# A two-layer graph network on one core: a carve-out of 32 KB for GpSimd's descriptors, and three tables that move to make room

## The chip, the cores and the metric

The kernel runs on one core of a Trainium2 chip. The metric is the device time of the whole program in microseconds, as a median of runs; less is better. A core has TensorE (PE; its weight loads are shown apart as PEld), VectorE (DVE), ScalarE (ACT), GpSimd (POOL) and SyncE (SP), 16 DMA engines, and the on-chip memory SBUF of 128 partitions. Transfers issued by SP and ACT go over one kind of queue ("hardware_dynamic" in the profile), those issued by GpSimd over another ("software_dynamic"); GpSimd issues all gathers.

## What is computed

The graph has 12500 nodes of 64 features and 200000 edges sorted by target (dst). Two layers follow each other, each behind a layer norm and a ReLU, each added to x:

```
h = relu(layernorm(x));  x = x + L0(h)      # attention over a node's edges, softmax, weighted sum, elu
h = relu(layernorm(x));  x = x + L1(h)      # edge MLP, segment sum, node MLP

L0:  h = h @ W; e = leaky_relu((h@a1)[src] + (h@a2)[dst]); softmax over the edges of one dst
     out[n] = sum over its edges of attention * h[src]
L1:  z = concat(h[src], edge_attr) @ W1a; batch norm over all edges; relu; @ W2a; segment sum by dst
     concat(h, sums) @ W1b; batch norm over all nodes; relu; @ W2b
```

## The kernel before

Everything is in one launch, in six blocks that a barrier of all engines separates. Each block holds one queue of instructions for each engine, written out by hand, with semaphores between them; nothing is reordered by a scheduler.

**The stages.** (1) Up to 64 us: x is loaded and normed, h @ W goes to a table in HBM (node_table, 65 floats a row). (2) The attention stage, 64 to 2229 us. (3) A short stage to 2381 us: carries between partitions are mended, the last row of each node is gathered from att_sums, and h1_table is written (the trace calls it h_table). (4) The edge MLP's first stage, 2381 to 4439 us. (5) The scan stage, to 5010 us: batch norm, ReLU and a running sum over edges on VectorE. (6) The node MLP, to 5214 us.

**Chunks.** The edges are cut in 98 chunks of 2048, that is 16 for each of 128 partitions (J = 16). In stages 2 and 4 GpSimd fetches the source node's row for each edge: `gather` (L254 to L256) is one indirect DMA for 128 rows, so a chunk is 16 gathers and a stage 1568. Two buffers alternate; a turn of the loop does both, so 32 gathers. Before a chunk GpSimd waits for its indices (idx_ready, copied by ACT) and for its buffer to be free: in stage 2 for VectorE's sums of two chunks before (s_sums), in stage 4 for TensorE's transposes of two chunks before (s_t). Its queue holds nothing else there.

**Stage 2.** VectorE splits each target number in two digits, dst = dst_hi * 98 + dst_lo, once at the start (L577 to L580), into two bf16 tables. `hot` (L564 to L571) makes one-hot rows of a chunk's digits by two comparisons of count_to with the tables, both in SBUF (L569: 128x2048 and 128x1568 elements). TensorE looks the target's score up with them, VectorE picks it (L596), adds the source's score, and runs the softmax sums along the edges (L606 to L625). `same` says whether an edge has the target of the edge before it: as a penalty (pen) in the running maximum, and as same_bf, written to HBM as same_row, for stage 5. After the first turn seg_mask, seg_len and row_no prepare the carry between partitions.

**Stage 4.** For each chunk SP loads the edge's own features (edge_attr, 256-byte rows) beside the gathered ones, TensorE transposes (L982) and multiplies, ACT copies, and SP stores z (z_store) and the rows of even edges (mlp_rows).

**Stage 5.** SP loads z back and one row of same_row into go_on; TensorE spreads it over the partitions (L1167); VectorE scans (L1211); GpSimd stores the sums with direct DMAs (L1223), 98 of them of 1024 rows each.

**Memory.** Every tile has a fixed place in SBUF for the whole program. [...] big is the largest tile (12544 floats a partition) and is reused by each stage.

Of the kernel before, what the change touches and what calls it, by code (L numbers as in the profile page):

```python
# [61 lines left out]
def build(  # L62
# [33 lines left out]
    f32, bf16, i32 = mybir.dt.float32, mybir.dt.bfloat16, mybir.dt.int32  # L96
    ALU, ACT, AX = mybir.AluOpType, mybir.ActivationFunctionType, mybir.AxisListType

    P = 128
# [3 lines left out]
    J = 16  # L103
    CE = P * J
    C = -(-E // CE)
    L = C * J
# [3 lines left out]
    NC = -(-N // P)  # L110
    NP = P * NC
# [5 lines left out]
    PAD_HI = 200  # L117
# [10 lines left out]
    with ctx:  # L128
        def sb(name, shape, dt=f32):
            return ctx.enter_context(nc.sbuf_tensor(name, shape, dt))  # L130

        def sem(name):
            return ctx.enter_context(nc.semaphore(name))

        def sems(name):
            return [sem(f"{name}{b}") for b in range(2)]
# [38 lines left out]
        src_t = sb("src_t", [P, L + 2 * J], i32)  # L175
        dst_i = sb("dst_i", [P, L], i32)
        dst_f = sb("dst_f", [P, L])
        prev_i = sb("prev_i", [P, 1], i32)
        prev_f = sb("prev_f", [P, 1])
        same = sb("same", [P, L])  # L180
        same_bf = sb("same_bf", [P, L], bf16)
        pen = sb("pen", [P, L])
        dst_hi = sb("dst_hi", [P, L + 2 * J], bf16)
        dst_lo = sb("dst_lo", [P, L + 2 * J], bf16)
        run_max = sb("run_max", [P, L + 1])
# [33 lines left out]
        big = sb("big", [P, NP])  # L219
        work = sb("work", [P, 10 * G * P + 2 * G * WR + 12 * NG])  # L220
        bank = [ctx.enter_context(nc.psum_tensor(f"bank{k}", [P, B], f32)) for k in range(8)]

        dve_steps = Steps(sem("s_dve"))

        def V(ins):

            dve_steps.link(nc.vector, ins)
# [19 lines left out]
        def by_run(flat):  # L247
            return flat.rearrange("(p l) -> p l", l=L)
# [12 lines left out]
        s_pads = sem("s_pads")  # L261
        s_const = sem("s_const")
        s_dst, s_src, s_x = sem("s_dst"), sem("s_src"), sems("s_x")
        s_w, s_wts = sem("s_w"), sem("s_wts")
        s_zero = sem("s_zero")
        s_dsts = sem("s_dsts")
        s_same = sem("s_same")
# [25 lines left out]
        with nc.Block() as blk:  # L293
            @blk.sync
            def _(sp):
# [10 lines left out]
                for lo, hi in CUTS:  # L306
                    sp.dma_start(dst_i[lo:hi, :], by_run(dst[0:(P - 1) * L])[lo:hi, :]).then_inc(s_dst, 16)
# [70 lines left out]
            def _(act):  # L378
# [52 lines left out]
                nc.scalar.copy(dst_f[:, :], dst_i[:, :]).then_inc(s_dsts, 1)  # L431
                act.wait_ge(s_dsts, 1)
                nc.scalar.activation(dst_i[:, :], dst_f[:, :], ACT.Copy, scale=1.0 / NC).then_inc(s_dsts, 1)
                act.wait_ge(s_dsts, 2)
                nc.scalar.copy(pen[:, :], dst_i[:, :]).then_inc(s_dsts, 1)
            @blk.vector
            def _(dve):
                nc.vector.memset(x_sb[96:P, NFULL:NC, :], 0.0).then_inc(s_pads, 1)
                for tile, v in [(dst_i[96:P, FULL:L], PAD_DST), (prev_i[:, :], -1), (b2a_pad[:, :], 0.0), (w_ext[:, :, :], 0.0), (src_t[96:P, FULL:L], NP - 1),
                                (src_t[:, L:L + 2 * J], NP - 1), (run_max[:, :], 0.0)]:  # L440
                    nc.vector.memset(tile, v)
                nc.vector.memset(same[:, 0:1], 0.0).then_inc(s_pads, 1)
                nc.vector.memset(ends_i[:, :], 0)
                nc.vector.memset(counts[:, :], 0.0)
                nc.vector.memset(dst_hi[:, L:L + 2 * J], PAD_HI)
                nc.vector.memset(dst_lo[:, L:L + 2 * J], 0.0)
# [76 lines left out]
        with nc.Block() as blk:  # L523
# [41 lines left out]
            def _(dve):  # L565
# [9 lines left out]
                dve.wait_ge(s_dsts, 3)  # L575
                nc.vector.tensor_scalar(diag[:, 0, :], ident[:, :], dst_f[:, L - 1:L], None, ALU.mult).then_inc(s_diag, 1)
# [6 lines left out]

                V(nc.vector.tensor_tensor(same[:, 1:L], dst_f[:, 1:L], dst_f[:, 0:L - 1], ALU.is_equal))
# [48 lines left out]

                V(nc.vector.tensor_scalar(seg_mask, dst_f[:, :], dst_f[:, 0:1], None, ALU.is_equal))
# [256 lines left out]
        go_on = [tile[0:1, 0:CE // 2].bitcast(bf16) for tile in (same, pen)]  # L891
# [34 lines left out]
        scale, shift = norm[:, 4:5], norm[:, 5:6]  # L926
# [496 lines left out]
```

## Time and profile before

| | us |
|---|---|
| median of 3 runs | 5224.59 (5219.54 to 5231.43) |
| span of the profiled execution | 5214.5 |
| median of the runs less that span | 10.1 |
| GpSimd busy | 3426.2 (66%) |
| VectorE busy | 2506.7 (48%) |
| TensorE busy, matmuls | 2373.8 (46%) |
| ScalarE busy | 1349.8 (26%) |
| moved by DMA | 549.10 MB, 105 GB/s |

The profile does not give the profiled execution's own time apart from its span, which runs from the first to the last instruction; what lies around it is taken from the runs. "Busy" leaves out waiting and issuing. In the timeline each row has its start, its duration, the engine, the line, the operation with output and inputs, and in brackets how long the engine was idle before it and what ended that; "issue" there means that it waited for nothing that the profile shows. [...]

### The profile page before, as it was taken

To read this page: it belongs to the slowest core of one execution; us is meant where nothing else is said; L and a number is where in the kernel's file an instruction comes from. 1 tells how busy PE (TensorE), PEld (TensorE's weight loads), DVE (VectorE), ACT (ScalarE), POOL (GpSimd) and SP (SyncE) were. 2 spreads that over 40 slices of the span, in tenths; PEclk is the share of its full clock that TensorE was granted. 3 is DMA by queue.
4 is the path that set the end of the run, shared out by engine and by line. 5 is a ranking of instruction groups with operands and counts; after the bars stand their busy time and mean duration, and the time that the engine had idled before them with its cause. 6 is when DMAs were issued, how large, how long until landed. Compare 5 with 4: busy or idle time off the path is not lost. (4 is left out here: it accounts for less than half of the span.)

```text
span 5214.5 us, 48662 instructions
## 1 busy us (share of the span) xinstructions
PE 2373.8 (46%) x12038; PEld 1695.0 (33%) x12038; DVE 2506.7 (48%) x7242; ACT 1349.8 (26%) x2141; POOL 3426.2 (66%) x3445
## 2 busy tenths in 40 slices
PE   4334333334334433302444444444444444777757
PEld 3333333333333333301223323323223223222225
DVE  6666666666666666653111111111111112888864
ACT  3111111111110111112223223223223323666633
POOL 4777777777777777766777777777777775111153
PEclk8666666666666666656777777777777777555557
DMA  3111111111111111123544544454454454888842
GB/s 87 45 50 49 49 49 49 49 49 49 50 49 49 49 49 49 50 50 86 133 127 122 132 128 122 132 129 122 127 133 122 131 130 119 274 269 273 270 142 69
DMA packets 512846, 549.10 MB, mean 105 GB/s; under 512 B 291872, under 2 KB 392674, under 8 KB 500158
## 3 DMA queue, kind: packets, MB, share of 16 engines
q1 hardware_dynamic: 390158, 377.50, 23.8%
q0 software_dynamic: 122368, 171.39, 15.0%
q14 instruction: 11, 0.09, 0.0%
q8 instruction: 5, 0.08, 0.0%
q10 hardware_dynamic: 304, 0.03, 0.0%
HBM read 280.05 MB, written 268.62 MB: 105 GB/s over the span
## 5 line engine op out<-in xcount | busy, mean ns | idle before, releaser
L255 POOL DMA_INDIRECT work<-node_table,idx x1568 | 1652.1, 1054 | 561.1 <-issue 499.9
L255 POOL DMA_INDIRECT big<-h_table,idx x1568 | 1482.6, 946 | 552.8 <-issue 525.1
L672 PE MATMUL bank<-tgt_n,big 128*128 128x98 f32 x3136 | 626.0, 391 | 868.9 <-ACT big L552 868.9
L1076 DVE COPY work<-bank 128x512 f32<-128x512 f32 x196 | 126.2, 685 | 1651.1 <-PE bank L995 1651.1
L982 PE MATMUL bank<-ident,big 128*128 128x128 f32 x1568 | 327.9, 364 | 1266.2 <-DMA big<-h_table,idx 1266.2
L672 PEld LDWEIGHTS bank<-tgt_n,big 128*128 128x128 f32 x3136 | 609.5, 303 | 889.2 <-ACT big L552 889.2
L982 PEld LDWEIGHTS bank<-ident,big 128*128 128x128 f32 x1568 | 274.2, 196 | 1443.7 <-DMA big<-h_table,idx 730.4
L1029 ACT COPY big<-bank 128x512 f32<-128x512 f32 x392 | 236.8, 604 | 1191.7 <-PE bank L982 1186.4
L1211 DVE TENSOR_TENSOR_SCAN big<-bank,big 128x512 f32<-128x512 f32 x392 | 502.9, 1283 | 67.3 <-DVE big L1211 58.9
L558 ACT ACTIVATE expo<-expd 128x32 f32<-128x32 f32 x98 | 22.4, 229 | 1914.0 <-DVE expd L613 1914.0
L988 PE MATMUL bank<-big,w1a 128*128 128x512 f32 x784 | 497.9, 722 | 0.0
L625 DVE SCALAR_TENSOR_TENSOR work<-work,expo 128x65 f32<-128x65 f32 x1568 | 450.0, 287 | 55.7
L1034 ACT COPY big<-bank 128x512 f32<-128x512 f32 x392 | 402.1, 1026 | 231.6 <-PE bank L988 231.6
L1223 POOL DMA_DIRECT2D mlp_rows<-work x98 | 86.9, 887 | 518.5 <-ACT work L1155 489.6
L1179 PE MATMUL bank<-ident,big 128*128 128x128 f32 x784 | 274.9, 453 | 117.6 <-DVE big L1211 117.6
L606 DVE TENSOR_TENSOR score<-work,tgt_e 128x16 f32<-128x16 f32 x98 | 18.6, 189 | 640.1 <-DMA work<-node_table,idx 640.1
L666 PE MATMUL bank<-big 128*128 128x98 bf16 x1568 | 130.3, 262 | 418.7 <-DVE counts L600 418.7
L596 DVE CUSTOM_DVE_ANT_0 big<-bank,big 128x98 f32<-128x98 f32 x1568 | 289.3, 255 | 32.8 <-DVE work L625 27.1
L1145 ACT ACTIVATE big<-big,norm 128x512 f32<-128x512 f32 x392 | 287.0, 805 | 3.4 <-PEq L928 2.5
L995 PEld LDWEIGHTS bank<-w1a,big 128*128 128x128 f32 x1568 | 228.1, 197 | 93.7 <-issue 93.7
L666 PEld LDWEIGHTS bank<-big 128*128 128x128 bf16 x1568 | 110.4, 128 | 435.3 <-DVE counts L600 435.3
L995 PE MATMUL bank<-w1a,big 128*128 128x128 f32 x1568 | 243.3, 279 | 0.0
(217 smaller groups left out, 3007.7 us busy)
## 6 DMA issues: line engine op xcount, KB each, us to landing
z_store<-big SPq DMA_DIRECT2D x98, 1024.0 KB, 4.2
big<-z_store SPq DMA_DIRECT2D x196, 512.0 KB, 5.5
att_sums<-work SPq DMA_DIRECT2D x98, 528.0 KB, 3.1
mlp_rows<-work SPq DMA_DIRECT2D x98, 512.0 KB, 6.3
mlp_rows<-work POOLq DMA_DIRECT2D x98, 512.0 KB, 5.4
big<-in_edge_attr_dram SPq DMA_DIRECT2D x97, 512.0 KB
work<-node_table,idx POOLq DMA_INDIRECT x1568, 2.4
big<-h_table,idx POOLq DMA_INDIRECT x1568
```

What stands on the lines that cost most here:

```text
L255: nc.gpsimd.indirect_dma_start(tile, None, table_, bass.IndirectOffsetOnAxis(ap=idx[b][:, i:i + 1], axis=0)).then_inc(signal, 16)
L596: last = nc.vector.tensor_tensor_reduce(picked[:, j, :], scores_of(j), hot_lo[b][:, j, :], 1.0, 0.0, ALU.mult, ALU.add, accum_out=tgt_e[b] ...
L625: ins = nc.vector.scalar_tensor_tensor(sums[b][:, j, 0:WR], last, expo[b][:, 0, j:j + 1], rows[b][:, j, :], ALU.mult, ALU.add)
L666: last = nc.tensor.matmul(bank[6][:, 0:NC], hot_hi[b][:, j, :], hot_lo[b][:, j, :], start=j == 0, stop=j == J - 1)
L672: last = nc.tensor.matmul(scores_of(j), hot_t[:, j * P:(j + 1) * P], tgt_n[:, :], start=True, stop=True)
L982: last = nc.tensor.transpose(bank[q % 2][:, k * P:(k + 1) * P], edge_in[b][:, 4 * q + k, :], ident[:, :])
L988: nc.tensor.matmul(bank[2 + q][:, :], w1a[:, :], edge_t[b][:, q * B:(q + 1) * B], start=True, stop=True).then_inc(s_z[b], 1)
L995: last = nc.tensor.matmul(bank[6 + q // 2][:, k * P:(k + 1) * P], edge_t[b][:, j * P:(j + 1) * P], w1a[:, :], start=True, stop=True)
L1034: nc.scalar.copy(z_sb[b].rearrange("f (p j) -> f j p", j=J)[:, 4 * q:4 * q + 4, :], bank[2 + q][:, :].rearrange("f (j p) -> f j p", p=P)). ...
L1145: nc.scalar.activation(z_act[b][:, q * B:(q + 1) * B], z_in[b][:, q * B:(q + 1) * B], ACT.Relu, bias=shift, scale=scale).then_inc(s_r[b], 1)
L1179: last = nc.tensor.transpose(bank[4 + b * QO + q][:, k * P:(k + 1) * P], odd, ident[:, :])
L1211: nc.vector.tensor_tensor_scan(z_sum[b][:, q * B:(q + 1) * B], bank[q][:, :], z_act[b][:, q * B:(q + 1) * B], last, ALU.mult, ALU.add).the ...
```

## The change

The program is built with a carve-out of 32768 bytes a partition for GpSimd's descriptors, where the default is 16384. To make room, three tiles go: the two digit tables (dst_hi, dst_lo) become the two halves of dst_i, which grows by 2 J columns, and same becomes the last 1568 columns of big, which the digits' remainder (rest) and seg_mask use too. What shares memory is put in order: the tables' padding is set after ACT has read dst_i, same[:, 0] is set after rest was last read, seg_mask waits until same was read (s_same), and go_on of stage 5 takes the first row of dst_f in the place of same's.

```
-        dst_i = sb("dst_i", [P, L], i32)
+        dst_i = sb("dst_i", [P, L + 2 * J], i32)
...
-        same = sb("same", [P, L])
...
-        dst_hi = sb("dst_hi", [P, L + 2 * J], bf16)
-        dst_lo = sb("dst_lo", [P, L + 2 * J], bf16)
...
+        dst_hi = dst_i[:, 0:(L + 2 * J) // 2].bitcast(bf16)
+        dst_lo = dst_i[:, (L + 2 * J) // 2:L + 2 * J].bitcast(bf16)
+        same = big[:, NP - L:NP]
...
-                                (src_t[:, L:L + 2 * J], NP - 1), (run_max[:, :], 0.0)]:
+                                (src_t[:, L:L + 2 * J], NP - 1)]:
                     nc.vector.memset(tile, v)
-                nc.vector.memset(same[:, 0:1], 0.0).then_inc(s_pads, 1)
+                nc.vector.memset(run_max[:, :], 0.0).then_inc(s_pads, 1)
                 nc.vector.memset(ends_i[:, :], 0)
                 nc.vector.memset(counts[:, :], 0.0)
-                nc.vector.memset(dst_hi[:, L:L + 2 * J], PAD_HI)
-                nc.vector.memset(dst_lo[:, L:L + 2 * J], 0.0)
...
                 dve.wait_ge(s_dsts, 3)
+                nc.vector.memset(dst_hi[:, L:L + 2 * J], PAD_HI)
+                nc.vector.memset(dst_lo[:, L:L + 2 * J], 0.0)
...
                 hot(0, 0)
 
+                V(nc.vector.memset(same[:, 0:1], 0.0))
                 V(nc.vector.tensor_tensor(same[:, 1:L], dst_f[:, 1:L], dst_f[:, 0:L - 1], ALU.is_equal))
...
+                dve.wait_ge(s_same, 3)
                 V(nc.vector.tensor_scalar(seg_mask, dst_f[:, :], dst_f[:, 0:1], None, ALU.is_equal))
...
-        go_on = [tile[0:1, 0:CE // 2].bitcast(bf16) for tile in (same, pen)]
+        go_on = [tile[0:1, 0:CE // 2].bitcast(bf16) for tile in (dst_f, pen)]
...
-    nc = _bacc.Bacc("TRN2", target_bir_lowering=False, num_devices=1)
+    nc = _bacc.Bacc("TRN2", target_bir_lowering=False, num_devices=1, dynamic_dma_scratch_size=32768)
```

Where dst_i is loaded and converted it is now dst_i[:, 0:L]. The queues of GpSimd, TensorE, ACT and SP hold the same instructions in the same order. VectorE's differs in three places. The first is the program's start, before x has come; before:

```order
8 L441 MEMSET run_max 128x1569
9 L442 MEMSET same 128x1
10 L443 MEMSET ends_i 128x112
11 L444 MEMSET counts 128x98
12 L445 MEMSET dst_hi 128x32
13 L446 MEMSET dst_lo 128x16
14 L448 CAST part<-part_i 128x1 [waits s_const]
```

The three memsets of same, dst_hi and dst_lo are gone from there; ends_i and counts stay, and the cast to part follows on them. The second place is VectorE's start in stage 2, behind the barrier; after the change (big is here same, dst_i the digit tables):

```order
46 L575 MEMSET dst_i 128x32 [waits s_dsts]
47 L576 MEMSET dst_i 128x16
48 L577 TENSOR_SCALAR diag<-ident,dst_f 128x128
49 L578 SCALAR_TENSOR_TENSOR big<-pen,dst_f 128x1568
50 L579 SCALAR_TENSOR_TENSOR pen<-big,pen 128x1568 [waits s_dve]
51 L580 SCALAR_TENSOR_TENSOR dst_i<-big,pen 128x1568 [waits s_dve]
52 L581 SCALAR_TENSOR_TENSOR dst_i<-dst_i,dst_f 128x1568 [waits s_dve]
53 L568 TENSOR_TENSOR big<-count_to,dst_i 128x2048 [waits s_dve]
54 L568 TENSOR_TENSOR big<-count_to,dst_i 128x1568
55 L585 MEMSET big 128x1
56 L586 TENSOR_TENSOR big<-dst_f 128x1567 [waits s_dve]
```

The three memsets stand here now, two ahead of everything and one ahead of same; before, L576 was the first there, and same followed on the comparisons without a wait. The third place is behind the first turn of the loop:

```order
152 L627 SCALAR_TENSOR_TENSOR work<-work,expo 128x65 [waits s_dve] x16
153 L637 TENSOR_SCALAR big<-dst_f 128x1568 [waits s_same,s_sums1]
154 L638 TENSOR_REDUCE fix<-big 128x1 [waits s_dve]
155 L639 SCALAR_TENSOR_TENSOR fix<-part,fix 128x1 [waits s_dve]
```

Only the wait for s_same is new.

## Rows read from the trace of the kernel before

**Rows 1.** Page, busy us of each engine (share of the span) xinstructions
```profile
PE 2373.8 (46%) x12038; PEld 1695.0 (33%) x12038; DVE 2506.7 (48%) x7242; ACT 1349.8 (26%) x2141; POOL 3426.2 (66%) x3445
```

**Rows 2.** Windows: stretch, length, busy by engine (PE, PEld, DVE, ACT, POOL), clock, DMA share, GB/s
```profile
64.00:2229.00 2165.00, 846.33 (x6278) 808.55 (x6277) 1393.77 (x5893) 222.25 (x396) 1652.08 (x1568) 0.63 0.19 49
...
2381.00:4439.00 2058.00, 918.25 (x3938) 614.55 (x3938) 386.36 (x620) 617.60 (x893) 1482.63 (x1568) 0.73 0.48 126
4439.00:5010.00 571.00, 447.19 (x1161) 145.71 (x1160) 496.50 (x387) 379.59 (x581) 86.89 (x98) 0.50 0.85 266
```

**Rows 3.** Waits of GpSimd: instruction <- what it waited for: us, times, longest
```profile
POOL work L255 <- issue: 555.0, 1748, 2.1
POOL big L255 <- issue: 525.1, 1534, 6.1
...
POOL mlp_rows L1223 <- issue: 28.9, 6, 4.8
```

**Rows 4.** Timeline, attention stage, around a long wait of GpSimd: start, duration, instruction [idle]
```profile
222.48 0.94 POOL L255 DMA_INDIRECT work<-node_table,idx  x1 [0.30 <-issue]
...
224.98 2.28 DVE L569 TENSOR_TENSOR big<-count_to,dst_hi 128x2048 bf16<-128x2048 bf16 x1
...
225.43 2.66 POOL L255 DMA_INDIRECT work<-node_table,idx  x1 [2.00 <-issue]
...
228.39 1.39 POOL L255 DMA_INDIRECT work<-node_table,idx  x1 [0.30 <-issue]
...
246.33 0.94 POOL L255 DMA_INDIRECT work<-node_table,idx  x1 [0.30 <-issue]
...
2067.82 2.64 POOL L255 DMA_INDIRECT work<-node_table,idx  x1 [1.96 <-issue]
```

**Rows 5.** Timeline, edge MLP's first stage, GpSimd
```profile
2504.77 0.94 POOL L255 DMA_INDIRECT big<-h_table,idx  x1 [0.31 <-issue]
...
2524.73 0.94 POOL L255 DMA_INDIRECT big<-h_table,idx  x1 [0.30 <-issue]
2530.43 0.94 POOL L255 DMA_INDIRECT big<-h_table,idx  x1 [4.75 <-issue]
...
2549.15 0.94 POOL L255 DMA_INDIRECT big<-h_table,idx  x1 [0.31 <-issue]
...
2935.97 0.94 POOL L255 DMA_INDIRECT big<-h_table,idx  x1 [0.30 <-issue]
...
2963.01 0.94 POOL L255 DMA_INDIRECT big<-h_table,idx  x1 [6.12 <-issue]
...
4261.18 0.94 POOL L255 DMA_INDIRECT big<-h_table,idx  x1 [4.10 <-issue]
```

**Rows 6.** Page, DMA issues: last number is median us from issue to landing
```profile
work<-node_table,idx POOLq DMA_INDIRECT x1568, 2.4
```

**Rows 7.** Timeline, edge MLP's first stage, TensorE's first work on a chunk
```profile
2528.76 1.54 PE L982 MATMUL bank<-ident,big 128*128 128x128 f32 x6 [11.07 <-DMA big<-h_table,idx]
...
2550.31 1.97 PE L982 MATMUL bank<-ident,big 128*128 128x128 f32 x8 [12.22 <-DMA big<-h_table,idx]
...
2941.45 1.96 PE L982 MATMUL bank<-ident,big 128*128 128x128 f32 x8 [10.99 <-DMA big<-h_table,idx]
...
2961.25 1.97 PE L982 MATMUL bank<-ident,big 128*128 128x128 f32 x8 [10.31 <-DMA big<-h_table,idx]
```

**Rows 8.** Timeline, attention stage, a chunk without a long wait, GpSimd
```profile
1016.77 1.98 POOL L255 DMA_INDIRECT work<-node_table,idx  x1 [0.30 <-issue]
1019.05 1.40 POOL L255 DMA_INDIRECT work<-node_table,idx  x1 [0.30 <-issue]
...
1038.25 1.98 POOL L255 DMA_INDIRECT work<-node_table,idx  x1 [0.30 <-issue]
```

**Rows 9.** Windows of 2 us around the wait of 2530.43, columns as in rows 2
```profile
2525.00:2527.00 2.00, 0.00 (x0) 0.00 (x0) 0.00 (x0) 0.00 (x0) 0.68 (x1) 0.50 1.31 260
...
2529.00:2531.00 2.00, 2.00 (x9) 1.78 (x9) 0.00 (x0) 0.93 (x3) 0.57 (x1) 0.50 0.00 0
```

More of the change, by code:

```diff
@@ L306, in _ @@
                 for lo, hi in CUTS:
-                    sp.dma_start(dst_i[lo:hi, :], by_run(dst[0:(P - 1) * L])[lo:hi, :]).then_inc(s_dst, 16)
+                    sp.dma_start(dst_i[lo:hi, 0:L], by_run(dst[0:(P - 1) * L])[lo:hi, :]).then_inc(s_dst, 16)
                 sp.dma_start(dst_i[P - 1:P, 0:FULL],
@@ L430, in _ @@
                 act.wait_ge(s_dst, 64)
-                nc.scalar.copy(dst_f[:, :], dst_i[:, :]).then_inc(s_dsts, 1)
+                nc.scalar.copy(dst_f[:, :], dst_i[:, 0:L]).then_inc(s_dsts, 1)
                 act.wait_ge(s_dsts, 1)
-                nc.scalar.activation(dst_i[:, :], dst_f[:, :], ACT.Copy, scale=1.0 / NC).then_inc(s_dsts, 1)
+                nc.scalar.activation(dst_i[:, 0:L], dst_f[:, :], ACT.Copy, scale=1.0 / NC).then_inc(s_dsts, 1)
                 act.wait_ge(s_dsts, 2)
-                nc.scalar.copy(pen[:, :], dst_i[:, :]).then_inc(s_dsts, 1)
+                nc.scalar.copy(pen[:, :], dst_i[:, 0:L]).then_inc(s_dsts, 1)
             @blk.vector
```

## The prediction

> **What bounds the kernel now.** I read the engines' busy times and the stages first, then who waited for whom on GpSimd, then single stretches of the timeline. GpSimd is busy longest, 3426.2 us of 5214.5 [rows 1], and two stages hold nearly all of it: the attention stage (64 to 2229 us) and the edge MLP's first stage (2381 to 4439), with 1568 gathers each [rows 2]. In both, DVE, PE and ACT have room left and the DMA engines are at 0.19 and 0.48 of their time. Nearly all idle time of GpSimd there is "issue": it waits for nobody [rows 3]. It sets the pace, the others wait for its data, and a microsecond out of its row of gathers is one off the stage. A plain gather takes 0.94 us and the next begins 0.30 later, one in 1.25 us [rows 4].
>
> Not all of the "issue" time is even. In the attention stage (with the gathers of two short ones) it is 555.0 us over 1748 times; 1748 x 0.305 is 533.1, so 21.9 us are on top. In the MLP stage 525.1 - 1534 x 0.305 = 57.2 us are on top [rows 3]. The timeline shows where: the 114th gather of a stage begins after 2.00 us idle instead of 0.30 [rows 4], in the MLP stage after 4.75 [rows 5], and from there every 112th one, 13 times in each stage (225.43 is the first and 2067.82 the last in one, 2530.43 and 4261.18 in the other; 1344 gathers lie between, 12 x 112). No loop has this period: a chunk is 16 gathers and a turn 32. What ends the wait is a landing. The gather ahead of the first one begins at 222.48, gathers land there in 2.4 us [rows 6], so at 224.9, and the next begins at 225.43. In the MLP stage the gather of 2524.73 is the last one issued, and only after TensorE got the chunk before it (2528.76) does GpSimd go on, at 2530.43 [rows 5, 7]. I read this as a full store for descriptors: GpSimd lets all that is under way land before it takes room again.
>
> [...]
>
> **The change part by part.**
> 1. The larger carve-out. If the store holds twice as much, the first wait of a stage comes near the 227th gather and the next about 226 apart: 6 instead of 13 in each of the two stages. The other gathering stages have some 100 each and reach none. What one wait costs is the chunk that holds it, less a plain one.
>
> Attention stage. The chunk with the wait takes 246.33 - 222.48 = 23.85 us [rows 4], a plain one 1038.25 - 1016.77 = 21.48 [rows 8]. Of the 2.37 between them 1.69 are idle time (21.9 / 13), and 0.67 come from the two gathers behind the wait, 2.66 + 1.39 where two take 1.98 + 1.40 elsewhere, beside the two long comparisons of VectorE (L569; one starts at 224.98). 13 x 2.37 = 30.8 us now. As 112 is 7 chunks, each wait now falls on the second gather of a chunk, beside L569. Spaced 226 they fall on the gathers 4, 6, 8, 10, 12 and 14 of a chunk, mostly clear of it; there I take 1.75 (2.4 for landing, plus the 0.5 until GpSimd goes on, less the 1.25 that a gather takes anyway is 1.65; some land a little later). 6 x 1.75 = 10.5: gain 20.3 us. With 6 x 2.37 it is 16.6, and with waits half hidden behind L569 (an estimate of 1.2 each) 23.6.
>
> [...]
>
> MLP stage. A plain chunk takes 2524.73 - 2504.77 = 19.96 us, one with the wait 2549.15 - 2524.73 = 24.42 [rows 5]. On average a wait costs 57.2 / 13 = 4.40, at most 6.12 - 0.30 = 5.8 (at 2963.01). It is dearer because the DMA engines are full when it begins (1.31 from 2525 to 2527: edge_attr, z_store and mlp_rows) and empty at its end (0.00 from 2529 to 2531) [rows 9]: what is under way lands by about 2528.8, 4.1 us after its issue and not 2.4, and from there to GpSimd's next start 1.6 us pass, against 0.5 in the other stage; why, no row shows. Of the six new places the first (gather 4 of a chunk) and the last (14) lie at an edge of this load, 4.4 each; the four between lie in quiet stretches, at 2.4 + (0.5 to 1.6) - 1.25 = 1.65 to 2.75, and I take 2.2. 8.8 + 8.8 = 17.6 us: gain 39.6. With all six at 5.8 it is 22.4, with all at 1.65 it is 47.3.
>
> What is late next: TensorE starts a chunk the later behind GpSimd's boundary the longer the last wait is past, 1.16 us at 2550.31 (behind 2549.15) and 4.03 at 2528.76 (behind 2524.73) [rows 5, 7]; a wait sets it back. GpSimd would feel that only when a buffer is not free: it refills one 20 us later, and TensorE's whole work on a chunk is 918.25 / 98 = 9.4 [rows 2], so from 10 us of lag on. But the stage ends with TensorE. The last wait now lies six chunks ahead of the end, as for the 4.03; afterwards 13 chunks, and the largest lag seen is 5.5 (2941.45, behind 2935.97). I add 1.5 us, 0 to 3.
>
> 2. Everything else. Three small memsets leave VectorE's start, where it waits for x afterwards, and come back ahead of the attention stage's first digits and of same; an estimate is 0.1 us each, as 128x32 elements and fewer stand against the 2.28 of a 128x2048 operation [rows 4], and one of them has a wait on VectorE's own semaphore behind it. VectorE is moved by at most 0.5 us there, and GpSimd's first two chunks need only indices, not VectorE: cost 0, and 0.5 if that cover were gone. The new wait for s_same ahead of seg_mask is met by ACT's copy in the first half turn, long before VectorE comes there; queued behind it are seg_mask, three small steps of the carry and the loop, and GpSimd waits for the loop's sums two chunks later: 0. The digit tables keep shape and type, L569 reads them at another address, and the go_on rows load the same bytes into another tile: 0 for both, and no row gives a reason for more or less.
>
> 3. The scan stage (4439 to 5010) has waits of this kind too, six of up to 4.8 us before its direct DMAs [rows 3], but VectorE is busy 496.5 of 571 us there and sets the pace [rows 2]: having three instead gives 0.
>
> Sum on the profiled execution: 5214.5 - 20.3 - 39.6 + 1.5 = 5156.1. The median of the runs, 5224.6, lies 10.1 above that span; with as much around it, 5166.2. I forecast 5166 us.
>
> **The rivals.**
> - Nothing changes: what is full is not the carve-out but something of fixed size, or a wait half as frequent takes back twice as much at twice the price. For it: no row shows another size. Against: the scan stage waits six times in 98 DMAs of 1024 rows, the others 13 times in 1568 of 128 rows, so what fills up counts rows as a store of descriptors does, and the price follows the landing. About 5224.6.
> - TensorE's lag takes over: it grows by (4.03 - 1.16) / 6 = 0.48 us a chunk. If this went on, the landing of loaded gathers and not GpSimd's issue would set the MLP stage, at 19.96 + 0.48 = 20.44 us a chunk; 97 x 20.44 = 1982.7 against 97 x 19.96 + 57.2 = 1993.3 now. That stage would gain 10.6 and all 20.3 + 10.6 = 31: 5194 us. For it: the growth. Against: ahead of 2963.01 the lag had stopped growing, 5.5 and then 5.3 (2961.25, behind 2955.94).
> - Slower: a gather becomes dearer because GpSimd writes its descriptors into a store twice as long. Place: each of the 3334 gathers. It decides from 58.4 / 3334 = 18 ns on, 2% of 0.94 us; at 30 ns it adds 100 and gives 5266 us. Against: plain gathers take 0.94 wherever in the 112 they stand.
>
> **How the numbers follow.** The forecast has 0.77; its own range is 5154 to 5189, from 5224.6 less the largest gains (23.6 + 47.3) and less the smallest (16.6 + 22.4) plus 3 of lag. The lag has 0.10, nothing 0.08, slower 0.05. The runs of before lie some 6 us to either side of their median, so the range is 5148 to 5196, which takes in the first two cases but for their tails. 0.2% is 10 us, about what a measurement of this kernel can tell from no change. Faster 0.87, within 0.2% 0.08, slower 0.05.
>
> **What would show it.** In the profile after, six long idle times of GpSimd in each of the two stages, near the 227th gather and 226 apart, of 1.7 to 2.1 us in the attention stage and of 2 to 6 in the MLP stage; plain chunks still 21.5 and 19.97 us; the attention stage 17 to 24 us shorter and the MLP stage 20 to 47. The forecast is wrong if the spacing is still 112, if plain gathers or plain chunks take longer, or if TensorE's lag passes 7 us and GpSimd begins to wait for the bank of L982.

## The result, and the profile after

The changed kernel takes 5138.41 us in the median of four runs (5136.52 to 5146.57), the kernel before 5223.23 (5219.54 to 5231.43): a ratio of 0.9842, with 0.9828 to 0.9856 as its 95% interval. That is 84.8 us less, where the prediction gave 58.4 and a range down to 5148. The kernel became faster, as forecast, but the time lies 27.6 us under the forecast and outside the range.

The profiled execution of after is the slowest of its four (span 5144.9 us, 5146.57 with what lies around it, so 1.7 lie around it). With as little around it, the profiled execution of before would have taken about 5216.2, some 7 us under the median of the kernel before (an estimate). So the two profiled spans, 5214.5 and 5144.9, differ by 69.6 us only, and the stages are to be read one by one. From the start of the first gather or direct DMA to the start of the last one, in us:

| kernel | carve-out | attention | MLP | scan |
|---|---|---|---|---|
| before | 16384 | 2151.0 | 2016.8 | 564.6 |
| after | 32768 | 2132.1 | 1959.2 | 570.5 |
| difference | | -18.9 | -57.6 | +5.9 |

The other parts add 1.0: the start 0.4, the end (behind the last gather) 1.7, the short stages between -1.1.

GpSimd's waits in after (instruction <- what it waited for: us, times, longest) answer to [rows 3]:

```profile
POOL work L256 <- issue: 532.4, 1747, 0.3
POOL mlp_rows L1226 <- ACT work L1158: 509.6, 95, 40.7
POOL big L256 <- issue: 469.3, 1540, 0.3
POOL mlp_rows L1226 <- issue: 15.6, 3, 5.2
```

The longest "issue" idle time before a gather is now 0.3 us in both rows. The 57.2 us on top in the MLP stage and the 21.9 in the attention stage are gone to nothing, not to half. Only the direct DMAs of the scan stage still wait, three times instead of six. The timeline of the MLP stage in after (start, duration, instruction, idle before) shows the place where the forecast put a wait; 2648.31 is the stage's 228th gather:

```profile
2645.81 0.94 POOL L256 DMA_INDIRECT big<-h_table,idx  x1 [0.30 <-issue]
2647.06 0.94 POOL L256 DMA_INDIRECT big<-h_table,idx  x1 [0.31 <-issue]
2648.31 0.94 POOL L256 DMA_INDIRECT big<-h_table,idx  x1 [0.30 <-issue]
```

GpSimd's work itself did not change: the page of after gives for its engines and for its two rows of gathers (line, engine, operation, count | busy, mean ns | idle)

```profile
PE 2401.9 (47%) x12038; PEld 1719.7 (33%) x12038; DVE 2507.0 (49%) x7242; ACT 1349.1 (26%) x2141; POOL 3428.5 (67%) x3445
...
L256 POOL DMA_INDIRECT work<-node_table,idx x1568 | 1655.4, 1056 | 539.3 <-issue 477.6
L256 POOL DMA_INDIRECT big<-h_table,idx x1568 | 1482.6, 946 | 495.0 <-issue 469.3
```

POOL's busy time is 2.3 us from that of [rows 1], and the gathers' 1482.6 and 1655.4 are within 3.4 us of [rows 2]. The median chunk is 21.49 us in the attention stage and 19.97 in the MLP stage, as before. So on GpSimd time came only out of idle time.

The attention stage of this one execution gave back less than the 30.8 us that 13 waits cost in it, because a second kind of loss grew. A gather that begins just behind VectorE's L568 (L569 before) is held:

```profile
311.48 3.99 DVE L568 TENSOR_TENSOR big<-count_to,dst_i 128x2048 bf16<-128x2048 bf16 x2
311.50 3.07 POOL L256 DMA_INDIRECT work<-node_table,idx  x1 [0.30 <-issue]
...
314.88 1.40 POOL L256 DMA_INDIRECT work<-node_table,idx  x1 [0.30 <-issue]
```

Here a gather takes 3.07 us where it took 1.98 in [rows 8], and the chunk is some 1.1 us longer. Ahead of those rows the trace of before has

```profile
1015.52 0.94 POOL L255 DMA_INDIRECT work<-node_table,idx  x1 [0.31 <-issue]
1015.65 2.28 DVE L569 TENSOR_TENSOR big<-count_to,dst_hi 128x2048 bf16<-128x2048 bf16 x1
```

where the comparison began 0.13 us behind a gather's start: that gather kept its 0.94 and only the next was held. In both traces gathers that begin up to 23 ns behind the comparison's start keep their 0.94 us, and those that begin 25 to 124 ns behind it take 2.97 to 3.07; some 25 ns decide. A held gather ends 0.81 to 0.83 us behind the end of the comparison that holds it, in all 98 chunks of both traces. Chunks over 22 us were 12 in the kernel before (beside its 13 with a wait), and are 23 in after: 11 more at 1.07 us are 11.8, and 30.8 less 11.8 is 19.0, which is the stage's 18.9. Why the one holds the other is not shown. Only the gather is held in these traces: the comparison takes 2.28 to 2.35 us whether or not a gather was under way when it began.

### The profile page after: what moved, and what is told of

Its sections match the earlier page's. It is cut to its first block and busy times, and to the rows that moved or that the text cites. A ratio compares the mean times of both kernels' runs of the same rounds, so it can differ in the third digit from the quotient of the medians.

```text
span 5144.9 us, 48663 instructions
## 1 busy us (share of the span) xinstructions
PE 2401.9 (47%) x12038; PEld 1719.7 (33%) x12038; DVE 2507.0 (49%) x7242; ACT 1349.1 (26%) x2141; POOL 3428.5 (67%) x3445
## 5 line engine op out<-in xcount | busy, mean ns | idle before, releaser
L256 POOL DMA_INDIRECT work<-node_table,idx x1568 | 1655.4, 1056 | 539.3 <-issue 477.6
L256 POOL DMA_INDIRECT big<-h_table,idx x1568 | 1482.6, 946 | 495.0 <-issue 469.3
L985 PE MATMUL bank<-ident,big 128*128 128x128 f32 x1568 | 350.7, 383 | 1173.4 <-DMA big<-h_table,idx 1173.4
L985 PEld LDWEIGHTS bank<-ident,big 128*128 128x128 f32 x1568 | 288.8, 204 | 1354.7 <-issue 677.9
L1214 DVE TENSOR_TENSOR_SCAN big<-bank,big 128x512 f32<-128x512 f32 x392 | 502.9, 1283 | 73.2 <-DVE big L1214 65.2
L568 DVE TENSOR_TENSOR big<-count_to,dst_i 128x2048 bf16<-128x2048 bf16 x196 | 390.9, 2033 | 0.1
L1182 PE MATMUL bank<-ident,big 128*128 128x128 f32 x784 | 274.5, 453 | 124.0 <-DVE big L1214 124.0
L998 PEld LDWEIGHTS bank<-w1a,big 128*128 128x128 f32 x1568 | 243.5, 209 | 93.7 <-issue 93.7
```

Of the source, the lines that this page charges most:

```text
L256: nc.gpsimd.indirect_dma_start(tile, None, table_, bass.IndirectOffsetOnAxis(ap=idx[b][:, i:i + 1], axis=0)).then_inc(signal, 16)
L568: last = nc.vector.tensor_tensor(tile, count_to[:, 0:width].unsqueeze(1).broadcast_to([P, J, width]), wide(number[:, columns], J, width), ...
L985: last = nc.tensor.transpose(bank[q % 2][:, k * P:(k + 1) * P], edge_in[b][:, 4 * q + k, :], ident[:, :])
L1182: last = nc.tensor.transpose(bank[4 + b * QO + q][:, k * P:(k + 1) * P], odd, ident[:, :])
L1214: nc.vector.tensor_tensor_scan(z_sum[b][:, q * B:(q + 1) * B], bank[q][:, :], z_act[b][:, q * B:(q + 1) * B], last, ALU.mult, ALU.add).the ...
```

## The experiments

"Plain" kernels are the kernel before with one argument more, the carve-out's size; "shared" ones are the changed kernel with another number there. In the rows, line 255 or 256 is again the gather. The times of shared_16k and plain_18k are medians of ten and five runs, all others are single runs, and "before" beside a time is the kernel before as measured together with it. That so many gathers fit means, in the prediction's reading, that the store holds the descriptors of so many. The first long wait of a stage shows how many that are: 97 gathers stand ahead of it at 14080 bytes, 113 at 16384, 114 at 16512 and 115 at 16640, so a gather takes 143.7 to 144.7 bytes of the size (16384 / 114 and 16640 / 115). One of 112 rows takes 128.0 to 129.1 (14720 / 115 and / 114, as 114 fit there). In the DMA records of before a gather of the attention stage is 16 packets of 2080 bytes, 8 rows each, and 16 of 4 bytes; in gathers_of_112 it is 16 of 1820 bytes, 7 rows each, and 16 of 4. An estimate from these numbers, which the expectations count by: on each of the 16 DMA engines a descriptor for each row and one for the 4 bytes, so 9 or 8 an engine, and 144 / 9 as well as 128 / 8 are 16 bytes for each.

**Is it the size or the new layout, and how large must it be?**

```diff
-    nc = _bacc.Bacc("TRN2", target_bir_lowering=False, num_devices=1, dynamic_dma_scratch_size=32768)
+    nc = _bacc.Bacc("TRN2", target_bir_lowering=False, num_devices=1, dynamic_dma_scratch_size=16384)
```

and 18432, 20480, 24576 in the other three.

> The changed kernel (shared memory for the digit tables and same) with the carve-out back at 16384 bytes. Theory A (the long waits hang on the carve-out's size alone): 13 long idle times of GpSimd in each of the two gather stages, at the 114th gather and every 112th after it, of 2.0 us in the attention stage and 4 to 6 in the MLP stage, and the time of the kernel before, 5223 us (5213 to 5233). Rival B (the move of the tables took the waits away or gives part of the gain): fewer than 13 waits, or a time below 5205.

> The changed kernel with a carve-out of 18432 bytes (9/8 of 16384). If room is taken back only when the store is full (the reading of the prediction), the first long wait comes at the 129th gather and the next 127 apart, 12 in each stage, 5218 us. If GpSimd takes room back for nothing after some fixed number of DMAs that lies between 112 and 226 (rival C), the waits vanish in both stages from some size on; if that number is 128, they vanish about here: 0 or 1 wait and 5140 us.

> The changed kernel with a carve-out of 20480 bytes (5/4). Full store only: first wait near the 143rd gather, spacing 141 or 142, 11 in each stage, 5205 us. Rival C with a fixed number of DMAs between 112 and 141: no long wait, 5140 us. Rival D, by time (room is taken back by itself after some 180 to 280 us, longer than the 144 to 154 us between waits in the kernel before): spacing here is 178 us in the MLP stage and 190 in the attention stage, so the waits are still there.

> The changed kernel with a carve-out of 24576 bytes (3/2). Full store only: first wait near the 171st gather, spacing 169 or 170, 9 in each stage, 5190 us. Rival C: no long wait if the fixed number is below 170, 5140 us. Rival D (time): 213 us between waits in the MLP stage and 229 in the attention stage, so waits in the shorter one, the longer one or both, if the time lies above. [...]

shared_16k: 5230.33 us (5227.47 to 5238.27), before 5223.04; ratio 1.0016 (1.0007 to 1.0026). GpSimd's waits are those of before again:

```profile
POOL work L256 <- issue: 554.3, 1747, 2.1
POOL big L256 <- issue: 525.6, 1534, 6.1
```

with 13 waits a stage from the 114th gather on and every 112th after. The whole gain is the size; the layout with shared memory costs 7 us, and 5.9 of them stand in the scan stage, 570.5 us here too. shared_18k, 20k and 24k took 5138.97, 5143.57 and 5142.53, each with no long wait in a gather stage (MLP 1960.3, 1959.6, 1960.2). Two KB more do all that 16 more do, and none of these sizes has waits that only became fewer. The larger stores do hold more, as the scan stage shows: its first wait comes ahead of the 16th direct DMA at 16384, the 18th at 18432, the 20th at 20480, the 24th at 24576 and the 32nd at 32768.

**The size alone, without moving a tile.**

```diff
-    nc = _bacc.Bacc("TRN2", target_bir_lowering=False, num_devices=1)
+    nc = _bacc.Bacc("TRN2", target_bir_lowering=False, num_devices=1, dynamic_dma_scratch_size=18432)
```

17408 in plain_17k, 17920 in plain_17_5k; plain_18k_go_on has 18432 and the go_on rows in `dst_f` and `pen`, as the change has them.

> The kernel before, unchanged but for a carve-out of 18432 bytes; no tile shares memory. Theory C (GpSimd takes room back for nothing after a fixed number of gathers between 113 and 127 since the last time, if the store holds that many): no long wait in either gather stage, and without the 6 us that the shared layout costs in the scan stage: 564.6 us from the first to the last direct DMA instead of 570.5, the whole 5133 us (5126 to 5139). Rival: the waits went away only together with the shared layout: 13 waits a stage and 5223 us.

> The kernel before with a carve-out of 17408 bytes, room for 1088 descriptors an engine, 120 gathers of 9. Theory C: if the fixed number lies at or below 120, no long waits and 5133 us; if above, a first wait at the 121st gather and then every 119th, 13 in each stage, 5223 us. Rival E (any size over the default switches the waits off): no long waits in any case.

> The kernel before with a carve-out of 17920 bytes, 1120 descriptors, 124 gathers of 9. Theory C: no long waits if the fixed number is 124 or less; if it is above, as 128 less a few would be, waits at the 125th gather and then every 123rd, 12 in each stage, 5219 us.

> The kernel before with 18432 bytes and one part of the shared layout alone: go_on of the scan stage in dst_f instead of same. If the place of that row is what costs the scan stage 5.9 us, the stage takes 570.5 from the first to the last direct DMA and one scan in eight waits 0.31 us instead of 0.19 before it. If the cost is from VectorE's queue of instructions, which is one instruction longer in the changed kernel, it stays at 564.6.

plain_18k: 5129.27 us (five runs, 5123.81 to 5130.33), before 5220.14 (nine); ratio 0.9823 (0.9809 to 0.9836). Against the kernel before its ratio is better than the change's by 0.2%, though the two intervals just overlap. GpSimd's waits:

```profile
POOL work L255 <- issue: 532.7, 1748, 0.3
POOL big L255 <- issue: 468.8, 1538, 0.3
POOL mlp_rows L1223 <- issue: 29.2, 6, 4.9
```

Attention 2114.9, MLP 1959.3, scan 565.1 us. The attention stage is 36.1 below before: 30.8 for the waits, and the rest goes with the chunks over 22 us, of which only 2 are left (10 fewer would be 10.7 us; but its median chunk is 21.57 and not 21.49). The scan stage still waits six times, 29.2 us in all, and is within 0.5 us of before. 17408 and 17920 did as well (5128.39 and 5124.39, no wait in a gather stage). plain_18k_go_on had a scan stage of 565.1 (5127.08): the place of the go_on rows costs nothing.

**What in the layout costs the scan stage 5.9 us?** The change's new wait of VectorE alone, on top of plain_18k:

```diff
                 dve_steps.leave(1)
 
+                dve.wait_ge(s_same, 3)
                 V(nc.vector.tensor_scalar(seg_mask, dst_f[:, :], dst_f[:, 0:1], None, ALU.is_equal))
```

> The kernel before with 18432 bytes and one more instruction in VectorE's queue, the wait for s_same ahead of seg_mask, which is met when it comes. Theory: this one instruction moves all later code of VectorE, and that is what costs 5.9 us in the scan stage: 570.5 us from the first to the last direct DMA, 0.31 instead of 0.19 us before one scan in eight. If the shared memory itself costs it, 564.6 to 565.1. For the attention stage the same: if it is the code, 15 to 25 chunks of 22.5 us instead of 2.

5139.03 us; scan stage 571.0. VectorE's timeline in the scan stage, first of plain_18k:

```profile
4611.25 1.28 DVE L1211 TENSOR_TENSOR_SCAN big<-bank,big 128x512 f32<-128x512 f32 x1 [0.67 <-DVE big L1211]
4612.72 1.28 DVE L1211 TENSOR_TENSOR_SCAN big<-bank,big 128x512 f32<-128x512 f32 x1 [0.19 <-DVE big L1211]
4614.20 1.28 DVE L1211 TENSOR_TENSOR_SCAN big<-bank,big 128x512 f32<-128x512 f32 x1 [0.19 <-DVE big L1211]
```

then of plain_18k_wait, and of after:

```profile
4605.65 1.28 DVE L1212 TENSOR_TENSOR_SCAN big<-bank,big 128x512 f32<-128x512 f32 x1 [0.67 <-DVE big L1212]
4607.12 1.28 DVE L1212 TENSOR_TENSOR_SCAN big<-bank,big 128x512 f32<-128x512 f32 x1 [0.19 <-DVE big L1212]
4608.72 1.28 DVE L1212 TENSOR_TENSOR_SCAN big<-bank,big 128x512 f32<-128x512 f32 x1 [0.31 <-DVE big L1212]
```

```profile
4602.13 1.28 DVE L1214 TENSOR_TENSOR_SCAN big<-bank,big 128x512 f32<-128x512 f32 x1 [0.67 <-DVE big L1214]
4603.60 1.28 DVE L1214 TENSOR_TENSOR_SCAN big<-bank,big 128x512 f32<-128x512 f32 x1 [0.19 <-DVE big L1214]
4605.19 1.28 DVE L1214 TENSOR_TENSOR_SCAN big<-bank,big 128x512 f32<-128x512 f32 x1 [0.31 <-DVE big L1214]
```

The idle time of 0.19 is 0.31 at one scan in eight. There are 392 scans: 49 x 0.12 = 5.9 us. The scans themselves take 502.9 us in each of these kernels, and the idle time ahead of them is 67.3 in plain_18k and 73.2 in the other two. The wait stands in the attention stage, three stages earlier, and runs once. What it changes in the scan stage is only where that stage's instructions lie behind it in VectorE's program. That the place is the cause is my reading; the runs show that one instruction more brings the pattern. The expectation missed in the attention stage, which is not touched by it (2116.7 us, 3 chunks over 22, not 15 to 25). So the chunks over 22 us in after have another cause, which stays open. The MLP stage took 1963.1 us here against 1959.3, as each gather took 948 ns and not 946; with one run, this too stays open.

**What does GpSimd wait for, and why every 112th?** At the 144 bytes a gather that the first waits give (9 descriptors of 16 bytes), an estimate of what fits is 113 at 16384, 114 at 16512, 115 at 16640, 106 at 15360, 97 at 14080, 130 at 18816 and 225 at 32512. In gathers_of_112 a gather takes only 112 partitions, at the default size, so that the kernel leaves out 256 of a chunk's 2048 edges:

```diff
         def gather(tile, table_, b, i, signal):
-            nc.gpsimd.indirect_dma_start(tile, None, table_, bass.IndirectOffsetOnAxis(ap=idx[b][:, i:i + 1], axis=0)
+            n = 112 if table_ is node_table or table_ is h1_table else P
+            nc.gpsimd.indirect_dma_start(tile[0:n, :], None, table_, bass.IndirectOffsetOnAxis(ap=idx[b][0:n, i:i + 1], axis=0)
```

and gathers_of_112_14k has that with 14720, where the estimate gives exactly 115 by 8 descriptors each (128 bytes).

> The kernel before with a carve-out of 16512 bytes, room for 1032 descriptors an engine, 114 gathers of 9. Theory C (a fixed number of gathers between 113 and 120 after which room is taken back for nothing): if that number is 113 or 114, no long waits and 5128 us; if 115 to 120, a first long wait at the 115th gather and then every 113th, 13 in each stage, 5222 us. Rival E (any size over the default switches the waits off): none, 5128 us.

> The kernel before with the default carve-out, where each gather of the attention stage and of the edge MLP's first stage fetches rows for 112 partitions instead of 128, so that it leaves out 256 of the 2048 edges of a chunk. A gather then holds 7 + 1 = 8 descriptors an engine and 128 fit where 113 did. Theory C (what counts is how many gathers fit): no long wait in either stage at 16384 bytes. Rival E (the size in bytes counts): a first long wait at the 129th gather and then every 127th, 12 in each stage. The pace of a gather may change too and is no part of the test.

plain_16_1k: 5190.18 us, before 5226.22. It holds one gather more. The wait comes one gather later, ahead of the 115th, still every 112th from there, and is shorter. GpSimd's timeline, attention stage and MLP stage:

```profile
225.06 0.94 POOL L255 DMA_INDIRECT work<-node_table,idx  x1 [0.30 <-issue]
226.75 2.66 POOL L255 DMA_INDIRECT work<-node_table,idx  x1 [0.75 <-issue]
...
2510.53 0.94 POOL L255 DMA_INDIRECT big<-h_table,idx  x1 [0.30 <-issue]
2514.32 0.94 POOL L255 DMA_INDIRECT big<-h_table,idx  x1 [2.85 <-issue]
```

Both expectations for it missed: it waits, but every 112th gather and not every 113th, and for less. 0.75 us against the 2.00 of [rows 4] is one gather of 1.25 less: the end of the wait did not move. In the MLP stage they are 2.85 to 4.01 against 3.85 to 6.12, and the stage is 12.3 us shorter (2004.5), 0.95 a wait. gathers_of_112: 5105.6 us and no long wait in a gather stage at the default size (chunks 21.43 and 19.85), so it is not gathers that are counted but what each puts in, 128.0 to 129.1 bytes here and 143.7 to 144.7 in before.

The next three runs were made for theory G: room comes back in lots of exactly 112 gathers, when the lot's last gathers have landed, and a wait arises only where the store is full before that.

> The kernel before with a carve-out of 16640 bytes, 1040 descriptors, 115 gathers of 9. Theory G (room comes back in lots of 112 gathers, when the last gathers up to the lot's end have landed; a wait arises only where the store is full before that): in the attention stage a lot is back 2.95 us after gather 113 of a lot begins, the store is full 3.75 us after it, so no long wait; in the MLP stage it is back after 5.7 to 7 us, so waits before the 116th gather and then every 112th, of 2.0 to 3.3 us idle, about 1.2 less than with 16512 bytes; 5160 us (5145 to 5175). Rival F (the store is simply refilled when full): first wait at the 116th gather, spacing 114 or so in both stages, 2.0 us idle in the attention stage and 4.7 in the other.

> The kernel before with a carve-out of 15360 bytes, 960 descriptors, 106 gathers of 9: the store is full before a lot of 112 is. Theory G: the fixed 112 can't show here; waits at the 107th gather and 105 or 106 apart, 14 in each stage. Their price tells how GpSimd takes room back out of turn: 1.7 us over a plain idle time in the attention stage if it waits until the last gather has landed (5225 to 5235 us in all), 0.3 to 0.6 if it only has to look how far the DMAs are (about 5150 to 5180 us). Rival F expects the first.

> The kernel with gathers of 112 partitions (it leaves out 256 of a chunk's 2048 edges, as in the run at the default size) and a carve-out of 14720 bytes, 920 descriptors, 115 gathers of 8. Theory G with lots counted in gathers: as with 16640 bytes and full gathers, so no long wait in the attention stage and waits every 112th gather in the MLP stage. If lots are counted in descriptors (1008 of them, 126 gathers of 8) the store is full before a lot is: waits at the 116th gather and then every 114th in both stages, of the kind that the run with 15360 bytes shows.

plain_16_25k (5169.19 us, before 5213.94) came as G has it: no wait in the attention stage, and in the MLP stage 13 of 2.9 to 4.1 us, three gathers behind a chunk's end:

```profile
2493.31 0.94 POOL L255 DMA_INDIRECT big<-h_table,idx  x1 [0.30 <-issue]
2497.16 0.94 POOL L255 DMA_INDIRECT big<-h_table,idx  x1 [2.90 <-issue]
```

plain_15k missed: G put waits ahead of the 107th gather and some 105 apart, at 5150 us or more. With 1 KB less than the kernel before it took 5126.94 us and has no wait in a gather stage:

```profile
POOL work L255 <- issue: 532.8, 1748, 0.3
POOL big L255 <- issue: 470.6, 1544, 0.3
POOL mlp_rows L1223 <- issue: 38.0, 7, 5.9
```

gathers_of_112_14k: 5161.32 us, waits ahead of the 115th and every 112th, 0.74 to 0.88 us in the attention stage and 2.9 to 5.2 in the other. So 114 fit and not the 115 of the exact division, and the forecast of no wait in the attention stage missed with that.

This gave theory H, which the last three runs were made for. GpSimd issues until the store is full. Then it waits until the last gather of the last whole chunk has landed (the 16 of a chunk share one semaphore) and a fixed time more has passed since, and takes back everything up to that chunk's end. A store that is full well behind a chunk's end (106 is ten behind 96) then waits for nothing, and a smaller carve-out can be as good as a larger.

> The kernel before with a carve-out of 14080 bytes, 880 descriptors, 97 gathers of 9. Theory H (when the store is full, GpSimd waits until the last whole chunk of 16 gathers, all on one semaphore, has landed, plus 1.80 us, and takes back all up to it): full before the 98th gather, one gather behind the boundary at 96, so long waits there and every 96th gather, 16 in each stage, of 2.0 us idle in the attention stage and 4 to 6 in the MLP stage; about 5240 us. Theory G (lots of exactly 112, no cost where the store is smaller, as with 15360 bytes): no long waits, 5127 us.

> The kernel before with a carve-out of 18816 bytes, 1176 descriptors, 130 gathers of 9. Theory H: full two gathers behind the boundary at 128: waits before the 131st gather and every 128th, 12 in each stage, 0.75 to 0.9 us idle in the attention stage (as with 16512 bytes) and 2.9 to 4.0 in the MLP stage; about 5175 us. Theory G: no long waits, 5128 us, as with 18432 bytes, 384 less.

> The changed kernel with a carve-out of 32512 bytes, 2032 descriptors, 225 gathers of 9, so full one gather behind the boundary at 224. Theory H: long waits before the 226th gather and every 224th, 6 in each stage, 2.0 us idle in the attention stage and 4 to 6 or more in the MLP stage; 5175 us. Theory G: no long waits, 5140 us. In the changed kernel itself (32768 bytes) the store is full 3 gathers behind 224, where H expects waits in the MLP stage and none were seen; this run tells whether a store that large waits at all.

plain_14k: 5233.12 us, before 5223.37, and as H has it. 97 gathers fit, one behind a chunk's end at 96; it waits ahead of the 98th and every 96th from there, 16 times a stage:

```profile
POOL work L255 <- issue: 557.7, 1748, 2.0
POOL big L255 <- issue: 537.6, 1536, 5.9
```

The other two fell. In plain_18_4k 130 gathers fit by the estimate, two behind a chunk's end, and in shared_31_7k 225, one behind; the theory wanted waits every 128 and 224, and neither kernel has one in a gather stage (5127.46 and 5135.35 us). The changed kernel speaks against H too: 227 fit by the same estimate, three behind 224, where H wants waits in the MLP stage. plain_18_4k:

```profile
POOL work L255 <- issue: 532.8, 1748, 0.3
POOL big L255 <- issue: 468.4, 1537, 0.3
```

The landings in the trace's DMA records give the wait's end. From the landing of the last gather of the last whole chunk to GpSimd's next start, in both gather stages:

| kernel | waits | gathers taken back | us behind that landing |
|---|---|---|---|
| before, shared_16k | 52 | 112 | 1.798 to 1.800 |
| plain_16_1k, plain_16_25k | 39 | 112 | 1.797 to 1.800 |
| gathers_of_112_14k | 26 | 112 | 1.800 to 1.801 |
| plain_14k | 32 | 96 | 1.611 to 1.613 |

From these two steps alone, as an estimate: 16 gathers fewer are 0.187 us less, 11.7 ns a gather, and 1.799 - 112 x 0.0117 = 0.49 would be a fixed part. It goes by gathers and not by what each puts in, as gathers_of_112_14k with its smaller ones needs 1.80 too. The first wait comes ahead of the 98th, 114th, 115th and 116th gather at 14080, 16384, 16512 and 16640, as the estimate of what fits has it. The direct DMAs of the scan stage follow another rule: their idle time is the same at each wait whatever has landed, 4.81 to 4.82 us in before with every 14th and 5.19 in after with every 30th (with every 13th, at 15360, it is 5.9 and 4.8 in turn).

**What is shown and what stays open.** Shown: where the waits fall and when they end in the gather stages of the kernels that have them, and that all of the change's gain is their going. Open: why a store for 130 gathers or more never waits, even where it would be full one or two behind a chunk's end. It is not enough to exceed the default size, since 16512 and 16640 wait; for gathers the limit lies between 115 and 130 gathers. What lies between them in these runs tells nothing: 120 at 17408 and 124 at 17920 are far behind a chunk's end, and at 18432 (by 144 bytes), and in gathers_of_112 (by 128), the division gives exactly 128, which may be 127 as it is one less at 14720. Room must come back in another way there. One that goes by a count of DMAs, somewhere above 115 and up to 130, fits all these runs and was not tested: the scan stage, which still waits at 32768 (ahead of the 32nd, 62nd and 92nd), has only 98 DMAs and would never reach it. Open too: why each stage counts from an empty store, and why the number of chunks with a 3.07 us gather is 23 in after and 5 in shared_31_7k, which has the same layout.

## Why the prediction was right or wrong, point by point

- **"A full store for descriptors", which GpSimd waits on:** right. The size alone brings the waits and takes them away, and the first wait comes where 144 bytes a gather have the store full, at four sizes (ahead of the 98th, 114th, 115th and 116th gather).
- **"6 instead of 13 in each of the two stages":** wrong, and this is the step that failed. It is 0 instead of 13. 10.5 + 17.6 = 28.1 us were left in the sum for waits that are not there. The argument took a full store to mean a wait, and scaled one size's spacing. The experiments show the spacing to be a whole number of chunks, the largest below what fits, that a store full ten gathers behind a chunk's end has no wait (plain_15k), and that the 16384 of before lies at a bad place, one gather behind such an end. From 130 gathers on no wait was seen at all, which no row of before could tell; why stays open. That 32768 bytes hold twice the 113 gathers, from which the sum has its first wait near the 227th, no run shows, as nothing waits there; the runs with 97, 113, 114 and 115 gathers go with the size, and the scan stage's first wait moves from the 16th to the 32nd direct DMA. But how long a store is and what waiting for it costs are two questions.
- **What a wait costs now, 13 x 2.37 and 13 x 4.40:** right. The MLP stage lost 57.6 us where 57.2 were on top. The attention stage lost 36.1 in plain_18k and 18.9 in after, around 30.8, with the chunks over 22 us as most of the difference. The 18.9 lies inside the forecast 17 to 24 by luck: it is the whole 30.8 less 11 slow chunks that the sum did not have, and not 20.3 for half of the waits.
- **"GpSimd lets all that is under way land", with 0.5 and 1.6 us unexplained behind it:** wrong in the mechanism. It waits for the last gather of the chunk before, and the rest is 1.80 us in both stages: that gather landed at 223.63 for the start at 225.43, and at 2528.63 for 2530.43. In the attention stage it had been issued 1.25 us ahead of the one the sum took, hence the 0.5 there. The prices of 1.75 and 2.2 for a wait at another place rest on that, and no run tests them.
- **TensorE's lag, 1.5 us and not a new bound:** right that it stops growing. In after, behind the first four chunks, it goes up and down between 3.8 and 6.7 us, GpSimd's idle times ahead of a bank are the plain 0.3, and chunks stay at 19.97. The 13 waits had set it back to some 1.2 us; without them it still falls back from about 6 to about 4, why, no run shows. From the last gather to the first direct DMA after is 0.8 us longer than before, where 1.5 were put.
- **The small edits, cost 0:** wrong by 5.9 us. Where they run they cost nothing, as argued (start +0.4). But with the wait for s_same, which moves every later instruction of VectorE by one place, one scan in eight waits 0.12 us longer. The go_on rows cost nothing (plain_18k_go_on). The tables have no run of their own; by the medians the shared layout costs 7.3 us, so 1.4 beyond the 5.9.
- **Scan stage, three waits instead of six give 0:** right. In the same layout the stage takes 570.5 us with six waits (shared_16k) and with three (after).
- **The rivals:** "nothing changes" and "a gather becomes dearer" fell with the result, the latter on 0.94 us still; the lag fell on the 19.97. None of them was a case with no waits left, and that case was missing: 5214.5 - 30.8 - 57.2 + 1.5 gives 5128.0 for the span.
- **"With as much around it", 10.1 us:** wrong. In the executions that have both figures, 1.6 to 1.9 us lie around the span. The rest of the 10.1 is that the profiled execution of before was faster than its median. That 5128.0 + 10.1 comes out at 5138, and that the miss of 27.6 is so near the 28.1 of the waits, is luck. Between the spans the forecast was 11.2 us too high (5156.1 against 5144.9): 28.1 for the waits, less 11.9 in the attention stage and 5.9 in the scan stage, and small terms. The other 16.6 are the distance of each profiled execution from its median, +10.1 before and -6.5 after.

## What to carry to other kernels

Evenly spaced "issue" gaps of GpSimd in a row of DMAs, with a period that no loop has (every 112th gather, where a chunk is 16), were here the mark of a full descriptor store. Count the DMAs between them, and set this against the groups that share a semaphore: in the stores of up to 115 gathers here, the loss is decided by how few DMAs behind such a group's end the store is full. The size is one argument, so run three or four of them, a smaller one too, before any tile is moved to make room; here 15360 and 18432 bytes did, in the old layout, at least what 32768 did in the new. The larger store took the waits away entirely, 13 a stage to none, so a forecast that scales it down needs the zero as a case of its own.

## What the runs showed of the hardware

- When the store is full in a gather stage and GpSimd waits, it goes on 1.80 us after the landing of the last gather of the last whole group, in all of 117 waits with 112 gathers to take back, and 1.61 us in 32 waits with 96.
- A carve-out 1 KB smaller than the 16384 of before is faster by 87.0 us (5126.94 against 5213.94, one run and its own comparison), and one of 14080 slower by 9.8 (one run and its own comparison), with 16 waits a stage in the place of 13.
- One instruction more in VectorE's program, a wait that is met, went with 5.9 us more in a stage that runs some 4 ms later: 0.31 instead of 0.19 us ahead of every eighth scan. Why is not shown.
- A gather of 0.94 us takes 1.98 or 3.07 beside VectorE's 128x2048 comparisons, and some 25 ns between the two starts decide which. It ends 0.81 to 0.83 us behind the comparison's end, and the comparison is not held.
